# First group ahead in the last stage, inverse roots by logarithm and exponential on ScalarE, first layernorm split over two engines, first recurrent sweep at 512 columns

### Which function is being tuned?

```python
x = _layernorm(x + _L0_gnn_ref(x, ...), axis=-1)   # edge attention: per-source softmax over 256 edges
x = _layernorm(x + _L1_gnn_ref(x, ...), axis=-1)   # two graph layers, then recurrent sweeps
x = _layernorm(x + _L2_gnn_ref(x, ...), axis=-1)   # two graph convolutions
x = _layernorm(x + _L3_gnn_ref(x, ...), axis=-1)   # masked attention
# _layernorm: (x - mean) / sqrt(var + 1e-5) over 128 features
# _L1_gnn_ref (h = relu(adj @ (x @ Wg + bg)), twice), then:
for p in range(1, MAX_SKIP + 1):                    # MAX_SKIP = 4
    nw = Tv // p
    wins = h[:, :nw * p, :].reshape(Bv * nw, p, Hd)
    last = _lstm_last(Wih[p - 1], Whh[p - 1], bih[p - 1], bhh[p - 1], wins)
    h = h.at[:, jnp.arange(nw) * p + (p - 1), :].set(last.reshape(Bv, nw, Hd))
# one LSTM step:
c = sigmoid(f) * c + sigmoid(i) * tanh(gg)
h = sigmoid(o) * tanh(c)
# _L2_gnn_ref: h = relu(x @ w_loop + adj @ (x @ w_neigh) + b), twice; (x + h) * 0.5
# _L3_gnn_ref: softmax(where(causal, q @ k.T * scale + adj, -1e30)) @ v @ Wo
```

### What was edited?

- The first sweep has one step of 512 columns per group, each gate in a PSUM bank of its own; the order of units changes accordingly.
- ScalarE no longer computes the next unit's first gate ahead of the squash in sweep four. VectorE makes the new cell from three products of one width each, instead of a combined one of two widths and one more.
- Inverse roots are exp(-0.5 ln(var + eps)) on ScalarE, but for one, which stays a power on GpSimd. Table loads are placed by hand.
- In the first layernorm ScalarE scales the second group and VectorE the first; each then moves its own group's product out of PSUM.
- The products of the attention's weight matrices (w3T) move from the end of the recurrent stage to before the first layernorm's products; KEEP_WARM falls from 9 to 4.
- In the two last stages group 0 goes ahead, and some copies out of PSUM change engines. The last statistics start after half of a group's products.

The helpers that place gates, cells and their semaphore counts are left out below, as is code that only goes away.

```diff
--- before.py
+++ after.py
 LN_EPS = 1e-5
 NEG = -1e30
 WARM_UP = 12
-KEEP_WARM = 9
+KEEP_WARM = 4
 STRIP = 32
...
 
 
 
-    STEPS = [(1, 0, h * GRP // 2, GRP // 2, P) for h in range(2)]
-    STEPS += [(p, s, 0, GRP, P // p) for p in range(2, SKIPS + 1) for s in range(p)]
+    STEPS = [(p, s, P // p) for p in range(1, SKIPS + 1) for s in range(p)]
     LAST = len(STEPS) - 1
 
-    UNITS = [(0, 0), (1, 0), (0, 1), (2, 0), (1, 1)]
-    UNITS += [unit for k in range(3, LAST + 1) for unit in ((k, 0), (k - 1, 1))] + [(LAST, 1)]
+    UNITS = [(0, 0), (0, 1), (1, 0)]
+    UNITS += [unit for k in range(2, LAST + 1) for unit in ((k, 0), (k - 1, 1))] + [(LAST, 1)]
 
...
-            keep_warm(KEEP_WARM, bank(1, 2))
+            pe.wait_ge(S["s_late"], 16)
+            mm(bank(1, 2)[:, 0:P], wqT, wkT, start=True, stop=True)
+            mm(bank(1, 2)[:, P:2 * P], wvT, wo, start=True, stop=True).then_inc(S["w3_mm"], 1)
+            keep_warm(KEEP_WARM, bank(0, 2))
...
-            for g in range(G):
-                pe.wait_ge(S["ax1_ok"], g + 1)
+            for g, ready in enumerate(("ax1v_ok", "ax1_ok")):
+                pe.wait_ge(S[ready], 1)
                 project(bank(g, 3), ax1[:, g, :], wg0, start=False).then_inc(S["h1_mm"], 1)
...
-                for gates in gate_banks(k):
-                    for q in gates:
-                        m = mm(gate_at(k, g, q), lw[:, mat, q, :], h, start=opens and q == gates[0], stop=True,
-                               skip_group_check=True)
-                    if closes:
+                for q in gates_of(k):
+                    m = mm(gate_at(k, g, q), lw[:, mat, q, :], h, start=opens and opens_bank(k, q), stop=True,
+                           skip_group_check=True)
+                    if closes and ends_bank(k, q):
                         m.then_inc(S["l_gate"], 1)
...
+                    if b % 2:
+                        m.then_inc(S["zz_mm"], 1)
...
             with_h(1)
-            turn_and_spread(0)
+            turn_x2(0)
+            spread_x2(0)
             conv1(0)
-            turn_and_spread(1)
+            turn_x2(1)
             conv2_neighbours(0)
+            conv2_loop(0)
+            conv2_spread(0)
+            spread_x2(1)
             conv1(1)
-            conv2_loop(0)
+            mask_under_scores(0)
             conv2_neighbours(1)
-            conv2_spread(0)
+            turn(0)
             conv2_loop(1)
             conv2_spread(1)
-            mask_under_scores(0)
+            attention_queries(0)
+            attention_values(0)
+            attention_scores(0)
+            x3_under_result(0, 0, GRP)
             mask_under_scores(1)
-            keep_warm(2, bank(1, 0))
-            turn(0)
-            attention_queries(0)
             turn(1)
-            attention_scores(0)
             attention_queries(1)
-            attention_values(0)
+            attention_values(1)
             attention_scores(1)
-            attention_values(1)
-            x3_under_result(0, 0, GRP)
+            x3_under_result(1, 0, GRP // 2)
             turn_probabilities(0)
-            x3_under_result(1, 0, GRP // 2)
+            x3_under_result(1, GRP // 2, GRP // 2)
             attend(0)
             turn_probabilities(1)
-            x3_under_result(1, GRP // 2, GRP // 2)
             attend(1)
...
-            activation(table_in[:, 1:2], ones[:, 0:1], ACT.Exp)
+            load_set("natural_log_exp_and_others")
...
-            evacuate(ax1, 2, "ax1_mm", "ax1_ok")
+
+            def inverse_root(j, g, n):
+
+                act.wait_ge(S["mv_ok"], G * j + g + 1)
+                activation(log_var[:, j, g, :], moments[:, j, g, :, 1], ACT.Ln,
+                           bias=ln_eps[:, 0:1] if j == 2 else ln_eps[:, 1:2]).then_inc(S["root_ok"], 1)
+                act.wait_ge(S["root_ok"], n)
+                activation(rstd[:, j, g, :], log_var[:, j, g, :], ACT.Exp, scale=-0.5).then_inc(S["rstd_ok"], 1)
+
+            inverse_root(0, 0, 1)
+            act.wait_ge(S["w3_mm"], 1)
+            copy(w3T[:].rearrange("p k n -> p (k n)"), bank(1, 2)[:, 0:2 * P]).then_inc(S["w3_ok"], 1)
+            inverse_root(0, 1, 2)
+            act.wait_ge(S["x1shift_ok"], 1)
+            for b in range(GRP):
+                activation(tile(x1[:, 1, :], b), tile(bank(1, 1), b), ACT.Identity, bias=x1_shift[:, b:b + 1],
+                           scale=rstd[:, 0, 1, b:b + 1]).then_inc(S["x1s_ok"], 1)
+            act.wait_ge(S["ax1_mm"], 2)
+            copy(ax1[:, 1, :], bank(1, 2)).then_inc(S["ax1_ok"], 1)
             evacuate(h1, 3, "h1_mm", "h1_ok", ACT.Relu)
             evacuate(ah1, 0, "ah1_mm", "ah1_ok")
...
+            act.wait_ge(S["h2_mm"], 1)
+            activation(h_all[:, batches(0), :], by_batch(bank(0, 1)), ACT.Relu).then_inc(S["h2_ok"], 1)
+            load_set("exp_and_others")
+
+
+            def gates(k, g):
+                p, s = STEPS[k][:2]
+                for q in gates_of(k):
+                    act.wait_ge(S["l_gate"], banks_until(k, g, q))
+                    m = activation(gate_out(k, g, q), gate_at(k, g, q), ACT.Tanh, scale=0.5 if p == 1 else 0.25,
+                                   bias=gate_bias[:, p - 1, q:q + 1])
+                    if q == SLOT_G:
+                        m.then_inc(S["l_ig"], 1)
+                    if q == SLOT_F:
+                        m.then_inc(S["l_f"], 1)
 
             def squash(k, g):
-                w = width(k)
                 act.wait_ge(S["l_cell"], nth(k, g))
-                activation(tanh_c[:, g, k % 2, 0:w], gate_t[:, g, (k + 1) % 2, SLOT_S, 0:w], ACT.Tanh,
-                           scale=0.5).then_inc(S["l_tanh"], 1)
+                activation(tanh_of(k, g), cell_of(k, g), ACT.Tanh, scale=0.5).then_inc(S["l_tanh"], 1)
 
             act.wait_ge(S["bias_ok"], 1)
...
+            for unit in UNITS:
+                gates(*unit)
                 squash(*unit)
...
+            load_set("natural_log_exp_and_others")
...
             keep_x2T(0)
+            inverse_root(1, 1, 3)
             three_x2(0)
             relu_h1(0)
             keep_x2T(1)
             keep_n2(0)
+            keep_ax2(1)
             three_x2(1)
+            inverse_root(2, 0, 4)
             relu_h1(1)
             keep_n2(1)
-            load_table(ACT.Sqrt)
-            root_of(2, 0)
             keep_x3T(0)
-            root_of(2, 1)
-            load_table(ACT.Exp)
             keep_queries(0)
+            inverse_root(2, 1, 5)
+            keep_x3T(1)
             exponentials(0)
+            keep_attention_values(1)
             exponentials(1)
-            keep_pT(0)
-            load_table(ACT.Sqrt)
             keep_pT(1)
-            root_of(3, 0)
+            inverse_root(3, 0, 6)
             result(0)
-            root_of(3, 1)
+            inverse_root(3, 1, 7)
...
+                m.then_inc(S["mv_ok"], 1)
+
+            def normalise_tile(j, g, b, src, dst):
+                return v.tensor_scalar(tile(dst, b), src(b), moments[:, j, g, b, 0:1], rstd[:, j, g, b:b + 1],
+                                       ALU.subtract, ALU.mult)
 
             def normalise(j, g, src, dst, ok):
...
+                for b in range(GRP):
+                    normalise_tile(j, g, b, src, dst).then_inc(S[ok], 1)
+
+            def minus_mean(j, g, out):
+
+                return v.scalar_tensor_tensor(out=out, in0=moments[:, j, g, :, 0], scalar=-1.0, in1=rstd[:, j, g, :],
+                                              op0=ALU.mult, op1=ALU.mult)
+
+            for g in range(G):
+                dve.wait_ge(S["r1_mm"], g + 1)
+                moments_of(0, g, tiles(bank(g, 1)))
+            dve.wait_ge(S["rstd_ok"], 1)
+            for b in range(GRP):
+                if b == 2:
+                    dve.wait_ge(S["rstd_ok"], 2)
+                    minus_mean(0, 1, x1_shift[:]).then_inc(S["x1shift_ok"], 1)
+                normalise_tile(0, 0, b, tiles(bank(0, 1)), x1[:, 0, :]).then_inc(S["x1_ok"], 1)
+            dve.wait_ge(S["ax1_mm"], 1)
+            v.tensor_copy(ax1[:, 0, :], bank(0, 2)).then_inc(S["ax1v_ok"], 1)
+            dve.wait_ge(S["h2_mm"], 2)
+            v.tensor_scalar(h_all[:, batches(1), :], by_batch(bank(1, 1)), 0.0, None, ALU.max).then_inc(S["h2v_ok"], 1)
 
             def new_cell(k, g):
...
+                w, cell = width(k), cell_of(k, g)
+                i, gg, f = [gate_out(k, g, q) for q in (SLOT_I, SLOT_G, SLOT_F)] if STEPS[k][1] else \
+                    [gate_out(k, g, q) for q in (SLOT_I, SLOT_G)] + [None]
+                dve.wait_ge(S["l_ig"], nth(k, g))
                 if STEPS[k][1] == 0:
-                    v.scalar_tensor_tensor(out=cell, in0=now[:, SLOT_I, 0:w], scalar=1.0, in1=now[:, SLOT_G, 0:w],
+                    v.scalar_tensor_tensor(out=cell, in0=i, scalar=1.0, in1=gg,
                                            op0=ALU.add, op1=ALU.mult).then_inc(S["l_cell"], 1)
                     return
```

(118 more changed lines are left out.)

77 lines of the change are left out of this document (20 added, 57 removed), and 2 rows, old and new, of the table names.

### Where does the old version spend its time?

One profiled execution on the slowest core, in us unless ns is written; L12 is line 12 of the kernel. 1 busy time (PEld: TensorE's weight loads), 2 busy tenths in 40 slices (PEclk: granted clock), 3 DMA queues, 4 the chain that ended last, 5 costly groups with the idle time before them and its releaser, 6 DMA issues.

```text
span 122.0 us, 1827 instructions; the slowest of 8 cores (121.3 to 122.0 us)
## 1 busy us (share of the span) xinstructions
PE 109.2 (90%) x649; PEld 84.3 (69%) x649; DVE 71.9 (59%) x242; ACT 66.8 (55%) x176; POOL 14.2 (12%) x39
## 2 busy tenths in 40 slices
PE   5999997999999979999989979989799997899910
PEld 1399573597795858779889879967658763486700
DVE  1837896999900154384465653656883069668670
ACT  4068724021156795956777786774135462746770
POOL 6941000002400040230000000000330000000000
PEclk9999999999999999999999999999999999999996
DMA  4599950000000000000000000000000000000013
GB/s 91 148 329 315 334 193 0 3 0 0 0 0 5 0 3 0 0 0 0 0 0 5 0 0 0 0 5 0 0 0 3 0 0 0 0 5 0 0 51 121
DMA packets 2312, 4.91 MB, mean 40 GB/s; under 512 B 512, under 2 KB 896, under 8 KB 2304
## 3 DMA queue, kind: packets, MB, share of 16 engines
q1 hardware_dynamic: 2016, 4.74, 12.2%
q10 hardware_dynamic: 288, 0.07, 0.3%
HBM read 4.28 MB, written 0.52 MB: 39 GB/s over the span
## 4 chain that ended last, share of the span: by engine, by line
PE 64%; DVE 19%; ACT 12%; issue 2%; ACTq 0%
PE ps L538 22%; PE ps L373 11%; PE ps L385 6%; ACT gate_t L749 5%; PE ps L500 3%; DVE stats L988 3%; ACT tanh_c L769 2%; PE ps L649 2%; PE ps L629 2%; PE ps L394 2%; DVE uw L1030 2%; PE ps L560 2%; PE ps L600 2%; PE ps L432 1%; PE ps L527 1%
## 5 line engine op out<-in xcount | busy, mean ns | idle before, releaser
L749 ACT ACTIVATE gate_t<-ps,gate_bias 128x128 f32<-128x128 f32 (+2 forms) x78 | 26.7, 410 | 7.5 <-PE ps L538 7.3
L538 PE MATMUL ps<-hid,lw 128*128 128x128 f32 (+2 forms) x96 | 15.2, 306 | 0.5 <-DVE hid L1043 0.5
L538 PEld LDWEIGHTS ps<-hid,lw 128*128 128x128 f32 x96 | 13.5, 191 | 1.4 <-DVE hid L1043 0.9
L538 PE MATMUL ps<-h_all,lw 128*128 128x256 f32 x52 | 12.3, 389 | 0.8 <-DVE h_all L1043 0.7
L538 PEld LDWEIGHTS ps<-h_all,lw 128*128 128x128 f32 x52 | 9.6, 189 | 3.8 <-DVE h_all L1043 1.6
L769 ACT ACTIVATE tanh_c<-gate_t 128x256 f32<-128x256 f32 (+2 forms) x22 | 7.7, 356 | 6.1 <-DVE gate_t L1033 5.0
L1027 DVE SCALAR_TENSOR_TENSOR gate_t<-gate_t 128x256 f32<-128x256 f32 (+2 forms) x10 | 3.9, 393 | 11.7 <-ACT gate_t L749 11.7
L342 POOL TENSOR_TENSOR rstd<-var_eps,mhalf 128x4 f32<-128x4 f32 x4 | 4.2, 1040 | 56.0 <-DVE var_eps L996 56.0
L385 PE MATMUL ps<-warm 128*128 128x512 bf16 x23 | 8.0, 511 | 1.5 <-DVE warm L877 1.5
L1030 DVE SCALAR_TENSOR_TENSOR uw<-gate_t 128x256 f32<-128x256 f32 (+2 forms) x12 | 6.0, 496 | 5.5 <-ACT gate_t L749 5.5
L538 PE MATMUL ps<-h_quads,lw 128*128 128x128 f32 x60 | 7.9, 278 | 0.8 <-DVE h_quads L1043 0.7
(11 more groups left out here) (194 smaller groups left out, 203.8 us busy)
## 6 DMA issues: line engine op xcount, KB each, us to landing
lw<-lstm_w SPq DMA_DIRECT2D x3, 512.0 KB, 10.6
wl<-late SPq DMA_DIRECT2D x1, 704.0 KB, 9.2
xT<-xt SPq DMA_DIRECT2D x2, 256.0 KB, 4.3
x<-xn SPq DMA_DIRECT2D x1, 512.0 KB, 10.2
out<-o_s SPq DMA_DIRECT2D x2, 256.0 KB, 2.2
we<-early SPq DMA_DIRECT2D x1, 256.0 KB, 5.5
lw<-lstm_w SPq DMA_DIRECT2D x1, 256.0 KB, 5.7
rb<-row_bias SPq DMA_DIRECT2D x1, 192.0 KB, 5.4
```

Of the source, the lines that this page charges most:

```text
L538: m = mm(gate_at(k, g, q), lw[:, mat, q, :], h, start=opens and q == gates[0], stop=True, skip_group_check=True)
L749: return activation(gate_t[:, g, k % 2, q, 0:w], gate_at(k, g, q), ACT.Tanh, scale=0.5 if p == 1 else 0.25, bias=gate_bias[:, p - 1, q:q + 1])
```

### How fast was the old version?

| what | value |
|---|---|
| time, median of 3 runs | 123.92 us (123.76 to 124.18) |
| profiled execution's own time | 124.0 us |
| its span, slowest core | 122.0 us (cores 121.3 to 122.0) |
| granted TensorE clock | 0.984 to 0.997 of full speed |
| TensorE busy | 109.2 us (90%), 649 matmuls |
| VectorE busy | 71.9 us (59%) |
| ScalarE busy | 66.8 us (55%) |
| GpSimd busy | 14.2 us (12%) |
| chain that ended last | PE 64%, DVE 19%, ACT 12%, issue 2% |

### What was expected?

TensorE was taken to pace the recurrent stage, with the kernel latency-bound around it. First layernorm, recurrent stage and last stages summed as 123.9 - 0.6 - 0.5 - 2.0 = 120.8 us, range 119.3 to 122.6 us.

### Faster or slower?

Change in run time: -2.4%.

The changed kernel takes 120.98 us (median of 4 runs, 120.88 to 121.01); the kernel before took 124.0 us beside it. The ratio is 0.9756, 95% interval 0.9737 to 0.9775: 3.0 us faster. The forecast was 120.8 us, with a range of 119.3 to 122.6 us.

A forecast was written before the change was run, and what follows sets the result against it.

The forecast's parts named there:

- the recurrent stage: Recurrent stage: first-sweep wait covered and shorter cell products, less ScalarE's lost gate and added table load; net gain 0.5 us.
- the last stages: Last stages: first group leading, table load before the queries off the path, earlier last statistics; net gain 2.0 us.
- The first layernorm: First layernorm: short ScalarE steps replace the GpSimd power and ScalarE scales the second group beside VectorE; gain 0.6 us.
- 0.67 us for the first sweep: Start of recurrent stage: 512-column sweeps cover TensorE's 0.67 us wait for the first half sweep's nodes.
- 0.6 us for the cell's products: Ends of recurrent steps: combined product of 0.69 us becomes about 0.42 us, some four times; about 0.6 us gained.
- the loss put down to ScalarE: Recurrent stage: ScalarE loses the gate computed while waiting for the cell and gains a 1.28 us table load.
- The table load of 1.28 us ahead of the first gate: Start of recurrent stage: ScalarE gains this load, mostly beside TensorE's first product.
- the first group's lead: Last stages: first convolution ends about 3 us sooner; the second group's work then fills its layernorm and softmax waits.
- 1.28 us for the table load: Last stages: the 1.28 us table load before the queries leaves the path.
- a loss of 0.1 us for each final root: Last stages: each final root costs 0.1 us more.
- The 0.45 us for the early statistics: Last stages: the last statistics of 0.89 us start after half a group's products, gaining about 0.45 us.
- The strongest way to slower: ScalarE limits the recurrent stage, half the load is exposed, last stages yield only 1 us: 124.9 us; chance of slower 0.06.

### Why the total was right and two of its terms were wrong

**The main cause of the measured gain is the recurrent stage**: 2.16 of the 3.0 us, from 47.04 to 44.88 us between its first product and the products with the last hidden state. With the two last stages put back entirely, the kernel still ran at 0.9773 of the time before, against 0.9756 with the whole change. The prediction gave this stage 0.5 us and the last stages 2.0 us. The two errors are of opposite sign and almost equal size, and that is why 120.8 us came so near 120.98 us: the closeness is luck, not a sum whose terms held.

**The first layernorm**, foreseen at 0.6 us: 0.43 us, counted from its first statistics to the first recurrent product (11.56 us before, 11.13 us after). The reasoning held (logarithm and exponential take 0.30 and 0.21 us where the power took 1.04 us, ScalarE scales one group beside VectorE), the size was too large: normalising could start only 0.40 us sooner. The first group's inverse root was ready at 30.09 us, but VectorE takes both groups' statistics first, and normalising started at 30.62 us.

**The recurrent stage**, foreseen as 0.67 us for the first sweep and 0.6 us for the cell's products, less some 0.8 us for ScalarE's table load and its lost early gate (before, ScalarE computed the other group's first gate of sweep four ahead of the squash of a cell). The traces of the kernels with parts put back divide the 2.16 us:

| kernel | recurrent stretch, us |
|---|---|
| before: halves, combined product, early gate | 47.04 |
| 512 columns, combined product, early gate | 46.24 |
| 512 columns, separate products, early gate | 45.59 |
| 512 columns, separate products, no early gate (the change) | 44.88 |

- The first sweep at 512 columns, with its PSUM banks and its order of units, brought 0.80 us by this table, and 0.81 us the other way round, when only the halves were put back (45.69 us; 0.9795 of the time before). The term of 0.67 us was about right. The first step of the table also contains the new table load and the splitting of one copy between ScalarE and VectorE; the other way round does not, so that the two agree speaks for these costing next to nothing.
- The separate products brought 0.65 us with the early gate in place, as foreseen (0.6 us), and 1.22 us without it (46.10 against 44.88 us; with the combined product alone put back the kernel took 0.9866 of the time before). Without the early gate, a unit of sweep four takes 1.90 us with the combined product, ScalarE waiting 0.56 us for the cell; with separate products it waits 0.43 us and the unit takes 1.79 us, while TensorE is busy almost without a gap (5.94 of 6.00 us).
- **The step that failed is the loss put down to ScalarE.** Giving up the early gate gained 0.71 us beside the separate products, and 0.14 us beside the combined product (46.24 against 46.10 us). An engine with a fixed order that takes a gate ahead of a squash waits for that gate's products even when the cell is ready: 0.72 us of waiting where sweep four begins, with the squash 0.35 us after its cell, and the next squash 0.93 us later than without the early gate. The kernel with the early gate put back took 0.9791 of the time before; by the times alone this effect is not clear of their spread, by the stretches of the traces it is.
- The table load of 1.28 us ahead of the first gate cost nothing that the chain shows. It ran from 39.20 to 40.48 us beside TensorE's first products, TensorE is on the chain from 39.44 to 42.15 us, and ScalarE, two gates later, waited for TensorE again (0.17 us). The Trainium skill, in "ScalarE: Activation LUTs", section "What ACT_TABLE_LOAD costs", gives about 1.28 us for the load, and the trace agrees; it adds a drain that brings a switch to about 2.66 us, and in this trace the first gate started at 40.52 us, 0.04 us after the load's end, so the measurement decides for 1.28 us here.

**The last stages**, foreseen at 2.0 us, brought 0.32 us (31.71 to 31.39 us). **The step that failed is that the first group's lead would fill the waits to the benefit of the end.** The lead came as foreseen: the first group's convolution was ready 3.2 us sooner. But the second group ends the kernel, and its convolution came 1.7 us later, since TensorE takes the groups' work in turn. With the old order put back, together with the engines of some copies, and all else kept, the stretch took 30.86 us: the lead and its copies cost 0.53 us. The kernel's ratio then was 0.9706 against 0.9756, with intervals that overlap by a little, so the cost of 0.53 us rests on the traces.

The roots by logarithm and exponential and the early last statistics together brought 0.78 us (31.64 us with both last stages put back, 30.86 us with their order alone), where 1.28 us for the table load, 0.45 us for the statistics and a loss of 0.1 us for each final root were counted. By the same two kernels the second group's row maxima came 23.23 and 22.57 us into the stretch, so the new roots, with the table load gone, had given 0.66 us by then, half of the load's length. **The 0.45 us for the early statistics is a term that failed**, and they brought at most 0.14 us. The last root comes on ScalarE behind the first group's outputs. In the changed kernel the last statistics were done at 114.62 us, but these outputs, 1.51 us long, ran from 113.44 to 114.95 us, and the root started at 114.83 us as they ran out. From the start of those outputs to the start of the last ones it was 2.29 us with both last stages put back, 2.15 us with their order alone and 2.16 us with the whole change. A final root cost 0.02 us more, not 0.1 us: from its start to the first group's outputs it was 0.74 us before (115.44 to 116.18 us) and 0.76 us after (112.68 to 113.44 us). The logarithm and the exponential run back to back without a load between them (101.51 and 101.84 us), which agrees with the Trainium skill, "ScalarE: Activation LUTs", section "Table sets: the hidden batching unit", where one set holds both.

**The strongest way to slower** supposed that ScalarE would become the limit of the recurrent stage. It did so in one kernel: with the combined product put back and no early gate, the unit took 1.90 instead of 1.79 us. The separate products in the same change are what keeps ScalarE at TensorE's pace. The stage gained all the same: even that kernel's stretch was 0.94 us shorter than before (46.10 against 47.04 us).

What stays open: why the first sweep at 512 columns is worth 0.80 us was not divided further (larger instructions, the gates' PSUM banks, the wait of 0.67 us, or the order of the units). The lead was not tried without the copies that changed engines with it. Nor was the moving of the weight products tried alone, which cost no time that the traces show. The first layernorm's part was measured in the traces alone.

### What carries over to other kernels?

Where two groups share an engine, ask which group's result ends the kernel before giving the other the lead: here 3.2 us of lead, with the copies moved for it, cost 0.53 us at the end. In a fixed order, an operation that was put ahead to fill a wait is priced by the time at which its own input is ready, not only by the wait that it fills. And work that needs only part of the inputs (one product of the cell) should start on that part, which here was worth 0.65 to 1.22 us, depending on the order beside it.

### What was not expected of the hardware?

- The stretches repeat closely, between the eight cores of one execution (within 0.06 us in every kernel) and between executions whose earlier parts differ. The last one took 31.39 us in the changed kernel, in the one with the combined product put back and in the one with the halves put back, though these began it at 84.21, 86.74 and 85.59 us. Differences of some 0.1 us between traces could therefore be read, where the times of one kernel spread by 0.1 to 1 us.
- VectorE's product over 512 columns took 0.69 us in one place and 0.87 us in another, where GpSimd was copying in SBUF at the same time. Timeline of the changed kernel:

```profile
42.04 0.69 DVE L1041 SCALAR_TENSOR_TENSOR gate_t<-gate_t 128x512 f32<-128x512 f32 x1 [1.87 <-ACT gate_t L793]
...
44.61 0.33 POOL L375 COPY h_thirds<-h_all 128x84 f32<-128x84 f32 x1
44.62 0.87 DVE L1041 SCALAR_TENSOR_TENSOR gate_t<-gate_t 128x512 f32<-128x512 f32 x1 [0.50 <-ACT gate_t L793]
```

The kernel before shows the same at half the width: its product over 256 columns took 0.42 us, and 0.56 us at 44.71 us, beside GpSimd's copies. But in the changed kernel a product over 256 columns that began at 46.91 us, 0.03 us ahead of a copy, kept its 0.42 us. No run moved the copies, so that they are the cause is not shown.
